# Attention and feed-forward of a vision transformer in one block

## The chip, the cores and the metric

The kernel runs on one core of a Trainium2 chip. The time is the device time of one execution in microseconds (us); the kernel before took 4535.41 us as the median of three runs (4531.63 to 4535.84). A core has TensorE (PE, matrix products; PEld are its weight loads), VectorE (DVE), ScalarE (ACT), GpSimd (POOL) and SyncE (SP, which here issues DMAs). Each engine works through its own instructions in order, and waits on semaphores where it needs another's result.

## The reference

A batch of 64 images of 224x224x3, float32 throughout. D = 192, 12 heads in both attentions, NT = 196 tokens to an image.

```python
# tokens: the image and four shifted crops of it, in patches of 16x16, times W
concat = jnp.concatenate([images] + [_crop_shift_pad(images, oh, ow) for oh, ow in offsets], axis=-1)
h = x @ W + b
# attention over _layernorm(h), 12 heads of 64, with relative positions in keys and values
attn = jnp.einsum('bhqd,bhkd->bhqk', q, k) * scale
attn = attn + jnp.einsum('bhqd,qkd->bhqk', q, r_p_k) * scale
attn = jax.nn.softmax(attn, axis=-1)
out = jnp.einsum('bhqk,bhkd->bhqd', attn, v) + jnp.einsum('bhqk,qkd->bhqd', attn, r_p_v)
h = h + out @ proj_w.T + proj_b
# feed-forward over _layernorm(h): the 29 tokens with the lowest scores get attention, the others a mix
normed = _ln(hidden_states, g1, b1)
scores = jax.nn.sigmoid(jnp.einsum('bld,d->bl', normed, Wr) + br)
_, idx = jax.lax.top_k(-scores, k)
...
merged = jnp.where(attn_mask[..., None], attn_out, mix_out)
h2 = hidden_states + merged
ffn = jax.nn.gelu(_ln(h2, g2, b2) @ W1 + bf1, approximate=False) @ W2 + bf2
h = h + h2 + ffn
```

## The kernel before

There are four stages, each a block of its own with one program per engine; a block ends when all its engines are done. `tokenizer` makes the tokens, `attention_weights` prepares the weights, `attention` and `feed_forward` do what their names say. Between stages the tokens lie in HBM (`h_by_class`, `h_attended`).

`attention` goes through 8 groups of 8 images, each 12 heads: 96 heads to a group, 768 in all. Every engine's program is written out over `STEPS`, one step `t` per head, plus 8 steps in which the pipeline empties. In a step TensorE makes the logits of head `t` (`make_logits`), turns the probabilities of head `t - 2` (`turn`) and weighs the values of head `t - 3` (`weigh`); on odd steps it projects a pair of heads of the next image (`project`). VectorE takes the negated maxima, ScalarE the exponentials, VectorE the reciprocals, POOL multiplies (L1036), and VectorE copies the turned probabilities out of PSUM (`take_pT`, L1099). On even steps the result of a pair is copied out twice: the 64 output rows by ScalarE (`take_out`, L966 and L967), the 32 rows of sums by VectorE (`take_sums`, L1105). The sums go through HBM (`sums_out`, `sums_in`), are sorted on POOL (`sort_sums`) and give the values' share of relative positions.

Beside the heads of group g stands the rest of the work of its neighbours, at fixed steps of the group: the products with the sums of group g - 1 (`x_values`, every second step from 10, added by VectorE in `add_values`), their transposes (`x_out`, steps 41 to 48), the input transposes of group g + 1 (`x_in`, 49 to 56) and its bias products (`x_bias`, every second step from 58). All go through one PSUM bank, `X0`. The scores of group g - 1 for the router are finished in `router_scales` on POOL (step 69: a power, three small operations, a second power, one more) and ranked from step 77 on: transpose (`rank_in`), four rounds of maxima, choice, order and score on VectorE, transpose back (`rank_out`, step 91), `rank_tables`.

The last group has no next group beside which its rest could stand. After the 768 heads, TensorE does its 16 `x_values` over all eight banks and its `x_out`; VectorE then does the residual, the statistics and the scores, POOL the router's scales, and then the ranking runs, all one behind the other. Only then does the block end. `feed_forward` begins with 15 vector and 8 weight loads on ScalarE's queue, products that turn the norms' offsets into weight rows (`weight_rows`, L1459 and L1462), scaling on VectorE (`weight_scales`), and then works in steps, one per image, in a pipeline of four parts (a: normalize, keys, values, query; b: attention of the chosen tokens; d: mix and merge; c: the two large products). L1500 is the first transpose of part a, L1474 the logits of part b.

## Time and profile before

| What | Value |
|---|---|
| median of three runs | 4535.41 us |
| the profiled execution | 4540.12 us, its span 4538.3 us |
| mean granted TensorE clock | 0.978 |
| busy: TensorE, VectorE, ScalarE, POOL | 95%, 59%, 38%, 25% |
| tokens and weights | 0 to 303 us |
| attention: heads, then the last group's rest | 344 to 3201 us, to 3268 us |
| feed-forward: to its first transpose, to its end | 3301 us, 4538 us |
| TensorE on one head: logits, turn, weigh | 0.66, 0.34, 0.66 us |
| one projection; a value or bias product | 2.2 us; 1.4 to 1.7 us |
| VectorE: maxima, copy of turned probabilities, four copies of a projection | 0.56, 0.56, 1.45 us |
| POOL: normalization of a head; sorting of an image's sums | 0.84 us; 1.0 us |
| a group of 8 images in the loop | 362 us |

The table's last five lines are read from timelines of the loop. A busy share is a mean over stages; what a change is worth is read from TensorE's waits in the stage that it touches. The granted clock is 1.00 at TensorE's full 2.4 GHz and 0.50 at 1.2 GHz. An instruction's line, as L1036, is that of the kernel before; all of SBUF's tiles of these stages are parts of one tensor, `arena`, so its name tells little.

### The profile page before, as it was taken

What the parts mean: (1) busy time and instruction counts of PE and PEld (TensorE: products, weight loads), DVE (VectorE), ACT (ScalarE), POOL (GpSimd) and SP (SyncE); (2) the same over time, 40 slices, a digit from 0 to 9 for tenths busy, and PEclk for the clock granted to TensorE, in tenths of its full rate; (3) what the DMA queues carried; (4) which work ended last, traced back from release to release, by engine and by line L of the source; (5) the groups of instructions that cost most, each with busy time, mean ns of one, the idle gap of its engine ahead of it and who ended that gap; (6) DMA issues with size and microseconds to landing.
All of it is one profiled execution on the core that took longest, in us unless ns stands there. A gap on an engine that the chain in (4) does not pass through costs nothing. (4 is left out here: it accounts for less than half of the span.)

```text
span 4538.3 us, 86950 instructions
## 1 busy us (share of the span) xinstructions
PE 4327.7 (95%) x30948; PEld 4212.0 (93%) x30948; DVE 2679.2 (59%) x7388; ACT 1733.5 (38%) x5674; POOL 1138.0 (25%) x1557
## 2 busy tenths in 40 slices
PE   6969999999999999999999999998489999999999
PEld 6959999999999999999999999998489999999999
DVE  3127667767767767776776776677444444444444
ACT  0014443443444344344344344333034444444443
POOL 0002222222222232232223222223122222222222
PEclk9979999999999999999999999999789999999999
DMA  7733121112112112012111111111201101001010
GB/s 219 214 86 74 32 51 28 36 42 41 33 38 47 31 36 52 20 39 50 25 44 47 28 36 44 30 33 26 55 28 29 29 28 28 28 28 29 29 29 22
DMA packets 243716, 209.07 MB, mean 46 GB/s; under 512 B 52100, under 2 KB 229481, under 8 KB 242928
## 3 DMA queue, kind: packets, MB, share of 16 engines
q1 hardware_dynamic: 224754, 187.43, 17.0%
q10 hardware_dynamic: 17500, 11.83, 0.9%
q0 software_dynamic: 1056, 4.45, 0.4%
q8 instruction: 248, 4.06, 0.4%
q14 instruction: 158, 1.29, 0.1%
HBM read 135.05 MB, written 68.56 MB: 45 GB/s over the span
## 5 line engine op out<-in xcount | busy, mean ns | idle before, releaser
L1036 POOL TENSOR_TENSOR arena<-arena 98x392 f32<-98x392 f32 x768 | 645.6, 841 | 2116.1 <-DVE arena L1094 2115.8
L951 ACT ACTIVATE arena<-banks,arena 98x196 f32<-98x196 f32 x1536 | 638.0, 420 | 1074.3 <-DVE arena L1089 1073.8
L858 PE MATMUL banks<-arena,sb_vx 98*96 98x196 f32 x3072 | 643.1, 332 | 0.4 <-ACT arena L967 0.4
L828 PE MATMUL banks<-sb_kx,arena 96*98 96x196 f32 x3072 | 642.4, 331 | 0.2 <-issue 0.2
L1089 DVE TENSOR_REDUCE arena<-banks 98x2 f32<-98x392 f32 x768 | 430.8, 561 | 161.4 <-PE banks L828 148.1
L828 PEld LDWEIGHTS banks<-sb_kx,arena 96*98 96x98 f32 x3072 | 464.3, 165 | 5.1 <-issue 0.7
L858 PEld LDWEIGHTS banks<-arena,sb_vx 98*96 98x96 f32 x3072 | 445.2, 165 | 5.8 <-issue 0.5
L1099 DVE COPY arena<-banks 98x392 f32<-98x392 f32 x768 | 426.4, 555 | 23.0 <-PE banks L837 22.4
L837 PE MATMUL banks<-sb_ident,arena 98*98 98x98 f32 x3072 | 390.3, 249 | 36.6 <-POOL arena L1036 21.5
L1082 DVE COPY arena<-banks 64x196 f32<-64x196 f32 x384 | 135.8, 354 | 452.5 <-PE banks L812 452.4
L837 PEld LDWEIGHTS banks<-sb_ident,arena 98*98 98x98 f32 x3072 | 323.8, 128 | 82.8 <-POOL arena L1036 53.8
L811 PE MATMUL banks<-arena,sb_qkv_lo 96*128 96x196 f32 x1536 | 384.4, 331 | 1.6 <-ACT arena L939 0.9
L812 PE MATMUL banks<-arena,sb_qkv_hi 97*128 97x196 f32 x1536 | 382.1, 329 | 0.0
L944 ACT COPY sb_vx<-banks 98x256 f32<-98x256 f32 x384 | 143.0, 372 | 567.9 <-PE banks L819 567.9
L951 ACT ACTIVATION_READ_ACCUMULATOR arena<-banks,arena 98x1 f32 x1536 | 301.7, 196 | 0.0
L818 PE MATMUL banks<-sb_qkv_lo,arena 96*98 96x128 f32 x1536 | 293.5, 272 | 0.0
L819 PE MATMUL banks<-sb_qkv_hi,arena 97*98 97x128 f32 x1536 | 293.4, 272 | 0.0
L811 PEld LDWEIGHTS banks<-arena,sb_qkv_lo 96*128 96x128 f32 x1536 | 276.3, 192 | 4.3 <-DVE sb_kx L1085 1.9
L812 PEld LDWEIGHTS banks<-arena,sb_qkv_hi 97*128 97x128 f32 x1536 | 274.7, 190 | 0.0
L1593 PE MATMUL banks<-arena 128*98 128x192 f32 x1536 | 270.3, 326 | 0.7 <-ACT arena L1664 0.7
L867 PE MATMUL banks<-arena,sb_proj 128*96 128x196 f32 x1536 | 266.4, 328 | 0.8 <-ACT arena L967 0.8
L1719 POOL TENSOR_TENSOR arena<-arena 98x2 f32<-98x2 f32 x64 | 46.8, 732 | 861.7 <-DVE arena L1876 861.7
(240 smaller groups left out, 8278.9 us busy)
## 6 DMA issues: line engine op xcount, KB each, us to landing
arena<-in_xI SPq DMA_DIRECT2D x72, 384.0 KB, 4.8
bias_rows<-arena SPq DMA_DIRECT2D x32, 588.0 KB, 4.0
arena<-bias_rows SPq DMA_DIRECT2D x256, 73.5 KB, 2.7
sum_rows<-arena SPq DMA_DIRECT2D x256, 73.5 KB, 2.5
arena<-sum_rows SPq DMA_DIRECT2D x128, 147.0 KB, 2.5
arena<-h_attended SPq DMA_DIRECT2D x128, 147.0 KB
arena<-h_by_class SPq DMA_DIRECT2D x224, 72.0 KB
h_attended<-arena SPq DMA_DIRECT2D x64, 147.0 KB
```

Of the source, the lines that this page charges most:

```text
L811: mm(out, w["qkv_lo"][:, cols], xT_lo(g)[:, i, :], start=True, stop=False)
L812: t = mm(out, w["qkv_hi"][:, cols], xT_hi(g)[:, i, :], start=False, stop=True)
L818: mm(out, xT_lo(g)[:, i, c * TC:(c + 1) * TC], w["qkv_lo"][:, cols], start=True, stop=False)
L819: t = mm(out, xT_hi(g)[:, i, c * TC:(c + 1) * TC], w["qkv_hi"][:, cols], start=False, stop=True)
L828: t = mm(psum[0:TC, L0 + k % 2, c * NT:(c + 1) * NT], qx[0:KQ, h, c * TC:(c + 1) * TC], kx[0:KQ, h, :], start=True, stop=True)
L837: t = nc.tensor.transpose(psum[0:TC, T0, kc * NT + c * TC:kc * NT + (c + 1) * TC], prob[0:TC, k % 3, c, kc * TC:(kc + 1) * TC], w["ident"] ...
L858: t = mm(psum[0:KQ, bank_of(pair_use(u)), (k % 2) * NT:(k % 2 + 1) * NT], vx[0:TC, kc, k % H1, :], pT[0:TC, k % 2, kc, :], start=(kc == 0) ...
L951: e = nc.scalar.activation(prob[0:TC, k % 3, c, :], psum[0:TC, L0 + k % 2, c * NT:(c + 1) * NT], ACT.Exp, bias=nmax[0:TC, k % 3, c:c + 1], ...
L1036: tt(pr, pr, prec[0:TC, k % 3].rearrange("p (c o) -> p c o", o=1).broadcast_to([TC, 2, NT]), ALU.mult).then_inc(prob_ok, 1)
L1089: v.tensor_reduce(nmax[0:TC, k % 3], psum[0:TC, L0 + k % 2, 0:2 * NT].rearrange("p (c n) -> p c n", c=2), AX.X, ALU.max, negate=True).then ...
L1099: v.tensor_copy(pT[0:TC, k % 2], psum[0:TC, T0, 0:2 * NT].rearrange("p (c n) -> p c n", c=2)).then_inc(pT_ok, 1)
L1593: t = mm(psum[0:TC, U1, c * D:(c + 1) * D], gT[:, t3, c * TC:(c + 1) * TC], W2[:, t3, :], start=(t3 == 0), stop=(t3 == FT - 1))
```

## The change

Both stages share one block. `feed_forward` no longer opens a block of its own; it is called first and returns a `Stage` of functions that `attention` calls.

1. The 22 loads of weights and vectors are issued by SyncE at steps 51 to 72 of the last group (`load_weight`), the weight rows are made by TensorE at steps 82 to 88 and taken by VectorE a step later (`prepare_tensor`, `prepare_vector`). The scaling (`vector_first`) is VectorE's, behind the last projection's copy, in front of the last group's additions.
2. TensorE's program goes from the last `x_out` to feed-forward's first transpose, behind a wait for the last residual. The last group's statistics, scores and ranking are `late(s)` functions at the end of feed-forward steps 2 to 33 (images 56 to 63 need them at step 55); its two transposes are replaced by small DMAs through HBM. The rows of the last group are loaded for the residual at step 88 instead of after the loop.
3. In the loop the ranking of group g stands in group g + 2, at steps 13 to 37 of it, in eleven stages two steps apart (group 6: at steps 79 to 103 of the last group). POOL's router work is cut in three (steps 70, 74, 76). Sums are sorted on even steps. The copy of the sums moves from VectorE to ScalarE, into `take_out`. VectorE's additions, ranking stages and statistics stand ahead of its copies of a projection; the input statistics come at odd steps from 3 and their use from 25.
4. Feed-forward's tiles get other places, `arena` grows by the tiles that attention keeps, and in `tokenizer` three semaphores become one and the bias load is waited for with the fifth weight.

POOL's program in a middle group, heads 64 to 80, before: L1036 normalizes, L1029 and L1030 sort an image's sums, L1007 and L1015 are the powers.

```order
L1029 COPY arena<-arena 96x2
L1030 COPY arena<-arena 96x2x195
L1007 TENSOR_TENSOR arena<-arena,sb_mhalf 98x16
L1009 TENSOR_TENSOR arena<-arena 98x16
L1011 TENSOR_TENSOR arena<-arena 98x16
L1013 TENSOR_TENSOR arena<-arena,sb_eps 98x16
L1015 TENSOR_TENSOR arena<-arena,sb_mhalf 98x16
L1017 TENSOR_TENSOR arena<-arena 98x16
L1036 TENSOR_TENSOR arena<-arena 98x392 x2
L1021 TENSOR_TENSOR arena<-arena 98x16
L1036 TENSOR_TENSOR arena<-arena 98x392 x9
```

After: L1118 normalizes, L1111 and L1112 sort, L1087 and L1097 are the powers.

```order
L1118 TENSOR_TENSOR arena<-arena 98x392 x6
L1111 COPY arena<-arena 96x2
L1112 COPY arena<-arena 96x2x195
L1087 TENSOR_TENSOR arena<-arena,sb_mhalf 98x16
L1089 TENSOR_TENSOR arena<-arena 98x16
L1091 TENSOR_TENSOR arena<-arena 98x16
L1093 TENSOR_TENSOR arena<-arena,sb_eps 98x16
L1118 TENSOR_TENSOR arena<-arena 98x392 x4
L1097 TENSOR_TENSOR arena<-arena,sb_mhalf 98x16
L1099 TENSOR_TENSOR arena<-arena 98x16
L1118 TENSOR_TENSOR arena<-arena 98x392 x2
L1103 TENSOR_TENSOR arena<-arena 98x16
```

The six router operations stood in a row before two normalizations; now four stand before four normalizations, and two before two.

TensorE's program at the end of attention before: L757 to L765 are value products, L778 output transposes, L789 and L801 the ranking's, L1459 and L1462 the weight rows, L1500 the first transpose of feed-forward.

```order
L763 MATMUL banks<-arena,sb_pv_a 96x8
L765 MATMUL banks<-arena,sb_pv_b 96x8
L778 MATMUL banks<-sb_ident,arena 98x96 x32
L789 MATMUL banks<-sb_ident,arena 8x98 x2
L801 MATMUL banks<-sb_ident,arena 98x8 x6
L558 UNCONDITIONAL_BRANCH
L1451 UNCONDITIONAL_BRANCH
L1459 MATMUL banks<-arena 98x192 x8
L1462 MATMUL banks<-arena 97x384 x4
L1500 MATMUL banks<-arena 98x98 x4
L1524 MATMUL banks<-arena 96x196
```

After: L822 to L830 are value products, L843 the output transposes, L1722 the first transpose of feed-forward.

```order
L828 MATMUL banks<-arena,sb_pv_a 96x8
L830 MATMUL banks<-arena,sb_pv_b 96x8
L843 MATMUL banks<-sb_ident,arena 98x96 x32
L1722 MATMUL banks<-sb_ident,arena 98x98 x4
L1746 MATMUL banks<-arena 96x196
L1747 MATMUL banks<-arena 96x196
L1746 MATMUL banks<-arena 96x196
L1747 MATMUL banks<-arena 96x196
L1754 MATMUL banks<-arena 98x192
```

Ranking, block ends and weight rows have gone from between them.

SyncE's program at the end of the loop before, from the sums of image 61: L585 stores sums, L574 loads bias rows, L600 loads sums, L644 stores the router's table, L635 loads the residual's rows.

```order
L585 DMA sum_rows<-arena 96x1x196 x2
L574 DMA arena<-bias_rows 16x6x196 x2
L600 DMA arena<-sum_rows 96x2x196 x2
L585 DMA sum_rows<-arena 96x1x196 x2
L644 DMA router_stats<-arena 98x160
L585 DMA sum_rows<-arena 96x1x196 x2
L600 DMA arena<-sum_rows 96x2x196 x2
L635 DMA arena<-h_by_class 12x8x192 x7
L635 DMA arena<-h_by_class 6x8x192
L635 DMA arena<-h_by_class 1x8x192
```

After, from the last bias load: L598 loads bias rows, L659 the residual's rows, L624 the sums of image 62.

```order
L598 DMA arena<-bias_rows 16x6x196 x2
L659 DMA arena<-h_by_class 12x8x192 x7
L659 DMA arena<-h_by_class 6x8x192
L659 DMA arena<-h_by_class 1x8x192
L659 DMA arena<-h_by_class 6x8x192
L659 DMA arena<-h_by_class 1x8x192
L659 DMA arena<-h_by_class 12x8x192 x7
L659 DMA arena<-h_by_class 6x8x192
L659 DMA arena<-h_by_class 1x8x192
L659 DMA arena<-h_by_class 6x8x192
L659 DMA arena<-h_by_class 1x8x192
L624 DMA arena<-sum_rows 96x2x196 x2
```

The 22 loads of rows now precede the loads of the last two images' sums.

```diff
+    def sort_at(j):
+        return sums_at(j) + (3 if sums_at(j) % 2 else 4)
+    def rank_at(g):
+        return (g + 2) * NH + 13 if g < NG - 2 else (g + 1) * NH + 79
+    STAGES = ("low", "top", "top", "top", "top", "above", "tied", "order", "score", "sum", "share")
...
         def _(sp):
+                n = at(t, NG - 1, 51, 1, ffn.LOADS)
+                if n is not None:
+                    sp.wait_ge(h2_ok, GROUP * (NG - 1))
+                    sp.wait_ge(kb_stored[0], 16 * 2 * NG)
+                    sp.wait_ge(kb_stored[1], 16 * 2 * NG)
+                    ffn.load_weight(sp, n)
+                if t - (NG - 1) * NH == 88:
+                    rows_again(NG - 1)
-            rows_again(NG - 1)
-            for i in range(GROUP):
-                rows_out(NG - 1, i)
-            slots_out(NG - 1)
-            router_out(NG - 1)
...
+            router_out(NG - 2)
+            sp.wait_ge(router_stored, 16 * (NG - 1))
+            ffn.load_fields(sp, NG - 2)
...
+            ffn.sync(sp, late, slots_stored, h_out)
         def _(pe):
-                if t - g * NH == RANK_AT and g:
-                    rank_in(g - 1)
-                if t - g * NH == RANK_AT + 14 and g:
-                    rank_out(g - 1)
+                if rank_step(t, 0) is not None:
+                    rank_in(rank_step(t, 0))
+                if rank_step(t, 24) is not None:
+                    rank_out(rank_step(t, 24))
+                n = at(t, NG - 1, 82, 2, 4)
+                if n is not None:
+                    if n == 0:
+                        pe.wait_ge(r_low, 8 * (NG - 2) + 1)
+                    ffn.prepare_tensor(pe, n, X0)
...
-            rank_in(NG - 1)
-            rank_out(NG - 1)
+            pe.wait_ge(h2_ok, GROUP * NG)
+            ffn.tensor(pe)
         def _(act):
             def take_out(u):
...
                 cp(oT[DH1:2 * DH1, u % PAIRS, :], psum[0:DH1, bank, NT:2 * NT]).then_inc(o_ok, 1)
+                p = u % 6
+                cp(qx[DH1:KQ, 2 * p:2 * p + 2, :],
+                   psum[DH1:KQ, bank, 0:2 * NT].rearrange("p (e n) -> p e n", e=2)).then_inc(a_ok, 1)
         def _(pool):
...
                 tt(hsq, hsq, w["eps"][0:TC], ALU.add).then_inc(h2_pow, 1)
+            def router_shares(g):
                 pool.wait_ge(h2_pow, 6 * g + 4)
...
-                if s == 69 and g:
+                if s == 70 and g:
                     router_scales(g - 1)
-                if s == 71 and g:
+                if s == 74 and g:
+                    router_shares(g - 1)
+                if s == 76 and g:
                     router_products(g - 1)
         def _(dve):
-                if t >= 4 and t % 2 == 0 and (t - 4) // 2 < TOTAL // 2:
-                    take_sums((t - 4) // 2)
+                g = group_at(t)
+                n = at(t, g, VB_AT + 1, 2, JOBS)
+                if n is not None and g:
+                    add_values(g - 1, n)
...
+                for m in range(1, len(STAGES)):
+                    if rank_step(t, 2 * m) is not None:
+                        rank_stage(rank_step(t, 2 * m), m)
+                statistics(t, g)
                 j, p = (t - 5) // H1 + 1, (t - 5) % H1 // 2
                 if t >= 5 and t % 2 == 1 and j < nimg:
                     take_qk(j, p)
...
+            dve.wait_ge(y_psum, nimg)
+            dve.wait_ge(a_moved_a, 32 * nimg)
+            dve.wait_ge(a_moved_b, 32 * nimg)
+            ffn.vector_first(dve)
             for j in range(JOBS):
                 add_values(NG - 1, j)
             for i in range(GROUP):
                 residual(NG - 1, i)
+            def late(s):
+                i = s - 2
+                if 0 <= i < GROUP:
+                    h2_statistics(NG - 1, i)
+                    h2_moment(NG - 1, i)
+                    h2_product(NG - 1, i)
...
+            ffn.vector(dve, late)
```

The new function that makes the weight rows:

```python
    def prepare_tensor(pe, n, bank):
        if n == 0:
            pe.wait_ge(row_ready, 5)
            pe.wait_ge(weights_loaded, 16 * WEIGHTS)
        else:
            pe.wait_ge(w_taken, n)
        if n < 2:
            for e, name in enumerate((("Wk", "Wv"), ("Wq", "Wmq"))[n]):
                for f in range(2):
                    t = mm(psum[0:KA, bank, e * D:(e + 1) * D], bmat[:, f], W[name][0:HF, f], start=(f == 0), stop=(f == 1),
                           skip_group_check=True)
        else:
            for f in range(2):
                t = mm(psum[0:KB1, bank, 0:F // 2], b2mat[:, f], W1[0:HF, f, (n - 2) * F // 2:(n - 1) * F // 2],
                       start=(f == 0), stop=(f == 1))
        t.then_inc(w_psum, 1)
```

## Rows read from the trace of the kernel before

**Rows 1.** The page's busy line (busy us, share of the span, instructions).

```profile
PE 4327.7 (95%) x30948; PEld 4212.0 (93%) x30948; DVE 2679.2 (59%) x7388; ACT 1733.5 (38%) x5674; POOL 1138.0 (25%) x1557
```

**Rows 2.** Busy time by stretch: stretch, length, busy us per engine, clock, DMA share, GB/s.

```profile
1425.00:1665.00 240.00, 238.40 (x1820) 231.59 (x1819) 176.62 (x507) 96.38 (x375) 63.16 (x78) 1.00 0.16 34
3301.00:3342.00 41.00, 35.40 (x185) 32.16 (x186) 13.69 (x35) 10.11 (x28) 9.07 (x16) 0.75 0.10 29
3342.00:4538.00 1196.00, 1191.04 (x8136) 1184.51 (x8136) 526.22 (x1372) 539.80 (x1119) 333.84 (x552) 1.00 0.10 28
```

**Rows 3.** Timelines 3150 to 3310 (start, us, instruction, count, idle before): SyncE's queue, VectorE, TensorE.

```profile
3174.62 0.94 SPq L600 DMA_DIRECT2D arena<-sum_rows  x2
...
3200.40 12.01 SPq L635 DMA_DIRECT2D arena<-h_by_class  x22
...
3230.38 3.81 DVE L1136 TENSOR_TENSOR arena<-banks,arena 98x384 f32<-98x384 f32 x8 [0.70 <-PE banks L778]
...
3254.96 0.49 PE L789 MATMUL banks<-sb_ident,arena 98*8 98x98 f32 x2 [22.38 <-POOL arena L1021]
...
3285.68 5.30 PE L1459 MATMUL banks<-arena 96*98 96x192 f32 x16 [20.27 <-DMA arena<-in_Wm]
3290.82 2.74 PE L1462 MATMUL banks<-arena 96*97 96x384 f32 x8
3301.09 0.86 PE L1500 MATMUL banks<-arena 98*98 98x98 f32 x4 [7.53 <-DVE arena L1803]
```

**Rows 4.** TensorE's waits, 345 to 3190 (line, releaser: us, times, longest).

```profile
PE banks L837 <- POOL arena L1036: 21.2, 7, 4.3
PE banks L837 <- DVE arena L1099: 13.1, 27, 2.0
PE banks L789 <- issue: 8.3, 6, 1.4
PE banks L778 <- DVE arena L1127: 8.1, 7, 1.2
```

**Rows 5.** Timeline 1299 to 1312, POOL and TensorE.

```profile
1299.70 2.90 POOL L1007 TENSOR_TENSOR arena<-arena,sb_mhalf 98x16 f32<-98x16 f32 x1
...
1301.12 0.83 PE L858 MATMUL banks<-arena,sb_vx 98*96 98x196 f32 x4
...
1307.65 0.89 PE L837 MATMUL banks<-sb_ident,arena 98*98 98x98 f32 x4 [2.82 <-POOL arena L1036]
...
1308.34 1.51 PE L858 MATMUL banks<-arena,sb_vx 98*96 98x196 f32 x4
```

**Rows 6.** Busy time in 16 us around the wait for POOL, three groups of seven.

```profile
1304.00:1320.00 16.00, 13.18 (x67) 12.28 (x66) 5.51 (x16) 4.02 (x15) 5.47 (x7) 0.68 0.01 2
...
2758.00:2774.00 16.00, 13.18 (x94) 12.52 (x93) 7.19 (x19) 5.46 (x21) 6.87 (x8) 0.89 0.15 42
3112.00:3128.00 16.00, 11.74 (x62) 10.78 (x61) 7.06 (x19) 4.48 (x18) 7.31 (x10) 0.79 0.00 1
```

**Rows 7.** Groups by form (count, busy us, mean ns): VectorE in the loop, ScalarE in feed-forward.

```profile
L1105 DVE COPY arena<-banks 32x392 f32<-32x392 f32 x381 | 214.9, 564 | 15.7 <-PE banks L858 3.9
...
L1659 ACT COPY arena<-banks 98x392 f32<-98x392 f32 x61 | 29.6, 486 | 6.0
```

**Rows 8.** The fill: busy time of one stretch, and TensorE's timeline 3301 to 3345.

```profile
3318.00:3328.00 10.00, 10.00 (x45) 9.44 (x43) 2.24 (x6) 1.70 (x3) 2.34 (x5) 0.50 0.06 15
...
3316.80 0.57 PE L1524 MATMUL banks<-arena 96*96 96x196 f32 x2 [2.02 <-ACT arena L1659]
...
3342.61 1.49 PE L1474 MATMUL banks<-arena 96*116 96x196 f32 x8
```

**Rows 9.** TensorE's waits in the last group, 2865 to 3200.

```profile
PE banks L837 <- DVE arena L1099: 9.4, 11, 2.0
```

**Rows 10.** Timeline 3335 to 3342, POOL and VectorE.

```profile
3335.76 1.17 POOL L1723 TENSOR_TENSOR arena<-arena 116x588 f32<-116x588 f32 x1
3335.82 1.51 DVE L1882 TENSOR_SCALAR arena<-arena 98x192 f32<-98x192 f32 x2 [0.77 <-POOL arena L1719]
```

1174 lines of the change are left out of this document (633 added, 541 removed).

## The prediction

> **What bounds the kernel now.** I read the page's busy shares first, then the busy time by stage, then TensorE's own waits, and last the timeline around the longest of them. TensorE is busy for 95% of the span [rows 1], so a gain can only be time in which it waits or runs at its lower clock. The stages differ. A stretch inside an attention group has 238.4 us of TensorE work in 240 us at the full clock; feed-forward, 3342 to 4538, has 1191.0 in 1196 at 1.00; the fill of feed-forward's pipeline, 3301 to 3342, stands at a mean clock of 0.75 [rows 2]. Before that fill there is a hole. The last transposes of attention are followed by a wait of 22.38 us, then one image later in the program's order come the weight products at 3285.68, after a wait of 20.27 us for a weight's DMA, and the first transpose of feed-forward starts only at 3301.09 [rows 3].
>
> The loop of attention hides smaller waits: 21.2 us in 7 waits for POOL's normalization, 13.1 us in 27 for VectorE's copy of the transposed probabilities, 8.3 us at the ranking's transpose, 8.1 us at the first output transpose [rows 4]. The timeline shows the first kind. POOL's router step begins with a power of 2.90 us (a second one follows), its next normalizations end late, TensorE waits 2.82 us, and the weighing that takes 0.83 us elsewhere then takes 1.51 us [rows 5]. That is the second price: in the 16 us around this wait the granted clock is 0.68, in two more groups 0.89 and 0.79 [rows 6]. Seven groups have such a stretch (0.79 four times, 0.68 twice, 0.89 once); between them the clock is 1.00. The time lost is 16 us times what is missing to 1: 4 x 3.36 + 2 x 5.12 + 1.76 = 25.4 us. Waits of 1.2 to 1.4 us did not pull the clock down.
>
> **The junction.** The program after the change has no barrier, no ranking and no weight products between the last output transpose and feed-forward's first transpose (TensorE's pieces above). What ends last there is VectorE's residual: eight additions from 3230.38 for 3.81 us, to 3234.19 [rows 3]. The new wait is for the eighth of them. The first images' loads, the weight scaling (3295.36 to 3300.3 before, about 5 us) and the memsets go to VectorE at about 3202, behind the last output copy, while TensorE works on the first eight value products, which have eight banks and wait for nobody; VectorE then catches up at 0.6 us for each product of 1.4. So I cost them at nothing; without that cover they would cost their 5 to 6 us. One thing is late: the copy of the value sums moves from VectorE to ScalarE, behind two copies. A ScalarE copy of 98x392 takes 0.486 us, and the VectorE copy took 0.564 [rows 7]; starting 0.64 us later, it shifts the whole tail by about 0.65 us. First transpose at 3234.2 + 0.65 + 0.1 = 3235.0 instead of 3301.1: **-66.1 us**. Its bounds: -68 if the tail doesn't shift, -60 if VectorE's 6 us show.
>
> **The fill.** Before, the ten microseconds from 3318 on are wholly busy at a clock of 0.50, after a wait of 2.02 us for the copy of the second image's transpose; the third step starts at 3342.61, 41.5 us after the first [rows 8]. The first seven microseconds ran at half clock too, with some 5.3 us busy. If TensorE comes in warm, 2.6 + 5.1 = 7.7 us go. The wait for the copy stays, at the full clock even a little longer (about 2.35 us), between the 2.0 us that kept the clock in group 7 [rows 9] and the 2.82 that lost it, so I take half of one relapse of 3.4 us off: **-6 us** (0 to -9.5).
>
> **The loop of attention.** POOL's router step is cut in three (POOL's pieces above). Before, a normalization, the sorting of an image's sums (1.0 us) and 6.9 us of router work stood in a row after an odd head, in front of the normalization of the even head 70, which was due at once. Now sorting and the first part, 1.0 + 3.9 us, follow an even head; an odd head's transpose is due one long pair later. From the table's durations, counted from the even head's start: TensorE spends 1.66 us on an even head and 3.87 on an odd one, and a bias product of 1.5 on even ones in groups 1 to 6. POOL has normalized head 70 at 3.75, sorted at 4.8, done its router part at 8.7 and normalized head 71 at 9.5. TensorE asks for it two heads later, after the logits of head 73: at 3 + 3.87 + 3.16 + 0.66 = 10.8 in groups 1 to 6, so no wait, and at 1.66 + 3.87 + 1.66 + 0.66 = 7.85 in group 7, where 1.7 us remain. So 21.2 - 1.7: **-19.5 us**; and with no wait over 2 us the clock stays up: **-25.4 us**. Both together run from 0 (another wait of that length takes its place) to -46.6.
>
> The ranking goes two groups later, beside value products, in steps two heads apart. Its first transpose now waits for an addition that VectorE does ahead of its four copies of queries and keys, instead of ScalarE's copy after a projection: **-8.3 us**. The same reordering lets the first output transpose find its addition done: **-8.1 us**. Each is bounded by its row and zero. Of VectorE's 13.1 us I take 5 off: 9.4 us of them lie in 11 waits of the last group [rows 9], where the statistics of the group before (1.5 us in a pair of heads) and the ranking have no other product beside them; VectorE's pair sheds the sums' copy, 0.56 us, but the statistics stay: **-5 us** (-13 to +5).
>
> ScalarE takes over that copy 384 times. In a pair of heads it does 2.4 us of exponentials, 0.64 of output copies, 0.37 of values, and now 0.49: under 4 of at least 5.5 us, and 5.9 of 6.4 where it also takes two input transposes. The next exponential is put off by some 0.35 us, and what follows it, the reciprocal, waits for VectorE's four copies for over 1 us longer. No cost.
>
> **What is added.** The weight products now stand in the last group. Before they took 5.30 us at half clock and 2.74 us at full [rows 3]: 2.65 + 2.74 = **+5.4 us** on TensorE, which is full there. SyncE issues the last group's 22 residual loads ahead of the sums of image 62 (SyncE's pieces). They took 12.01 us of issuing; the sums' load went out at 3174.62 [rows 3], so it now goes out near 3186.7, lands 2.5 us later, and POOL, which needed it at 3188.4, holds one normalization: **+1.5 us** (0 to 7, the latter if POOL asks earlier). The ranking of group 6 now ends in the last heads, where no projection is left and TensorE's pair is 3.3 us against VectorE's 2.6 + 0.75 to 1.7: **+2 us**. The statistics of group 1 come at head 3 instead of 10, when its rows, issued until 363.0, have only just landed: **+0.7**. Later bias rows after ScalarE's copy: **+0.5**. The last group's ranking and its small DMAs lie beside images 0 to 30 of feed-forward; VectorE is 44% busy there, and they end 22 steps before image 56 needs them: 0.
>
> The Trainium skill speaks against that last zero. What the trace shows first: the two normalizing instructions of VectorE take 1.51 us beside POOL's 1.17 us multiplication [rows 10]. The Trainium skill's page "SBUF — State Buffer", section "SBUF: two separate sides", has the reason: VectorE in a two-port mode and GpSimd lock a shared port pair and "the other fully blocks". The trace agrees. By that rule POOL's two late powers could each hold VectorE for up to 2.9 us, of which some 2.2 us are slack before the next transposition of probabilities, so, as an estimate, the sum would be 1.4 us worse.
>
> **The sum.** -66.1 - 6 - 19.5 - 25.4 - 8.3 - 8.1 - 5 + 5.4 + 1.5 + 2 + 0.7 + 0.5 = -128.3 us. The profiled execution took 4540.1 us (span 4538.3), 4.7 above the median of 4535.4; its clock stretches and waits are those of the program, so I take the difference off the median: **4407 us**.
>
> **The rivals.**
> - *The loop gives nothing.* The junction is shortened, but new waits among the value products (ranking, input statistics and additions all precede VectorE's copies there) take the place of the old, with their clock stretches. For it: in the heaviest pair VectorE has 7.3 us against TensorE's 7.25. Against: its backlog falls on copies that are due only two heads later. Time: 4535.4 - 66.1 - 6 + 10.1 = 4473 us.
> - *Half of it.* One new wait of 2 to 3 us in each of groups 2 to 7, with 3.4 us of clock: 6 x 6 = 36 us, so 4443 us.
> - *Slower: ScalarE becomes the releaser.* The copy of the sums stands between two exponentials in every pair. If each pair of heads got longer by it, that is 384 x 0.372 (a ScalarE copy of 98x256) to 0.486 = 143 to 187 us, and the kernel would come out at 4535.4 - 128.3 + 143 to 187 = 4550 to 4594 us. It decides from 128.3 / 384 = 0.33 us per pair. Against it: ScalarE is not among TensorE's large releasers in the loop [rows 4].
> - *A cold fill.* Many short waits in the fill keep the clock at half for all of it: 26 us of work at 1.2 GHz instead of 2.4, and the fill lasts about 51 us instead of 35: 4407 + 15 = 4422 us. The Trainium skill's page "TensorE: Matmul & The Clock Gate", section "A second HAM failure mode: psum-queue depth-cycling", says that micro-idles between groups of matmuls make the clock oscillate. Rows 8 agree for this fill; by that rule alone this case would be the likeliest.
> - *It doesn't do what it says:* a wait in the last group (weights, rows of group 6's ranking on SyncE's queue) leaves the gap half open. Weights are issued over 22 heads, 80 us; nothing speaks for it.
>
> **How the numbers follow.** Forecast 70%, with its own range 4392 to 4420; half of the loop's gain 10%; none of it 8%; cold fill 8%; ScalarE 2%; the junction half open 2%. The low end, 4386, is the forecast with -68, -9.5 and all of VectorE's waits; the high end, 4445, takes in the cold fill and the half gain. What a measurement can tell from no change here is about 0.2%, 9 us. All cases but ScalarE's are faster by more: faster 0.97, same 0.01, slower 0.02.
>
> **What would show it.** TensorE's first feed-forward transpose directly behind the last output transpose, with a wait under 3 us between them, some 66 us earlier against the loop's end; no wait for POOL over 2 us in the loop, and a clock of 1.00 in every group; the weight products at full clock between heads 82 and 88 of group 7; the groups' period 352 us instead of 362; TensorE's work in feed-forward still 19 us an image. The forecast is wrong if ScalarE's copy of the sums is named as a releaser of TensorE's logits or exponentials, if clock stretches remain in the groups, or if the fill exceeds 42 us.

## The result, and the profile after

The changed kernel takes 4385.98 us (median of four runs, 4380.68 to 4387.03) against 4535.62 us for the kernel before in the same job: a ratio of 0.9666, 95% interval 0.9649 to 0.9682. The forecast was 4407 us, and the low end of its range, 4386, lies 0.02 us above the median, so the gain was larger than the whole range allowed. The direction and most terms held; one term was far too small.

The profiled execution of the changed kernel has a span of 4378.9 us, 159.4 less than before. Its page (busy us, share of the span, instructions; then the granted clock in 40 slices):

```profile
PE 4277.0 (98%) x30940; PEld 4194.4 (96%) x30940; DVE 2456.0 (56%) x7004; ACT 1911.5 (44%) x6058; POOL 1144.4 (26%) x1557
...
PEclk9979999999999999999999999999999999999999
```

TensorE is now busy for 98% of the span, against 95% [rows 1]. Busy time by stretch (stretch, length, busy us of TensorE, its weight loads, VectorE, ScalarE and POOL, clock, DMA share, GB/s): more than a whole group of the loop, the junction, the fill, feed-forward.

```profile
940.00:1350.00 410.00, 410.00 (x3119) 402.24 (x3117) 259.11 (x749) 201.02 (x720) 115.52 (x143) 1.00 0.18 39
...
3097.00:3143.00 46.00, 38.18 (x341) 35.48 (x339) 27.27 (x70) 5.04 (x17) 6.50 (x15) 0.96 0.19 48
3143.00:3183.00 40.00, 34.12 (x187) 31.13 (x186) 14.56 (x38) 10.10 (x28) 9.30 (x16) 0.79 0.12 35
3183.00:4379.00 1196.00, 1190.69 (x8133) 1184.24 (x8131) 546.38 (x1462) 537.39 (x1120) 348.51 (x559) 1.00 0.11 28
```

The loop runs without a gap at a clock of 1.00; feed-forward is as it was, 1196 us at full clock [rows 2]; the fill still has slow clock in it. TensorE's waits in the loop and the tail behind it (340 to 3140; line, releaser: us, times, longest), the four largest:

```profile
PE banks L904 <- POOL arena L1118: 3.8, 3, 1.5
PE banks L934 <- ACT arena L1042: 1.3, 1, 1.3
PE banks L822 <- DVE arena L1325: 1.2, 1, 1.2
PE banks L878 <- ACT arena L1011: 0.9, 1, 0.9
```

Against [rows 4], POOL's 21.2 us are 3.8, of which 1.0 lies before the last logits, in the last group, and the waits at the ranking's transpose and the first output transpose are gone. A middle group takes 349.9 us; before it took 361 to 364, and 352 were forecast. The junction (timeline: start, us, instruction, idle before): the last output transposes, the last residual, feed-forward's first transposes, its first projection.

```profile
3138.07 2.85 PE L843 MATMUL banks<-sb_ident,arena 96*98 96x96 f32 x32 [0.74 <-DVE arena L1210]
3142.59 0.54 PE L1722 MATMUL banks<-sb_ident,arena 98*98 98x98 f32 x4 [1.66 <-DVE arena L1219]
3143.70 0.94 PE L1746 MATMUL banks<-arena 96*96 96x196 f32 x2 [0.58 <-ACT arena L1863]
```

Between the first two stands a wait of 1.66 us, where 68.5 us passed before [rows 3]. TensorE still runs at full clock there (the first transposes take 0.54 us, against 0.86 at half clock before), and then the clock falls: the projection takes 0.94 us here and 0.55 at full clock.

Where the 159.4 us of the two traces lie, read from the first and last instruction of each stage:

| Stage | before, us | after, us | difference |
|---|---|---|---|
| to attention's first logits | 350.1 | 353.8 | +3.8 |
| first to last logits (768 heads) | 2839.6 | 2743.4 | -96.1 |
| last logits to the first tail value product | 14.4 | 16.7 | +2.4 |
| value products and output transposes of the tail | 28.6 | 26.9 | -1.7 |
| to feed-forward's first transpose | 68.5 | 1.7 | -66.9 |
| fill, to the third image's logits | 41.5 | 40.3 | -1.2 |
| the rest | 1195.7 | 1196.0 | +0.4 |

For the loop about -60 us were forecast, and it gave -96. The starts of the logits put this down to heads (numbered inside a group of 96; sums over the eight groups):

| Heads | what stands there | after less before, us |
|---|---|---|
| 0 to 40 | value products; ranking now; input statistics | -9.4 |
| 41 | first output transpose | -9.5 |
| 42 to 71 | output statistics, bias products | -8.8 |
| 72, 73 | POOL's router step and the clock | -46.2 |
| 77 | ranking's first transpose before | -10.6 |
| 78 to 95 | ranking before; weight products in group 7 now | -11.7 |

### The profile page after: what moved, and what is told of

Read it like the earlier page. It is cut to its first block and busy times, and to the rows that moved or that the text cites. A ratio compares the mean times of both kernels' runs of the same rounds, so it can differ in the third digit from the quotient of the medians.

```text
span 4378.9 us, 86966 instructions
## 1 busy us (share of the span) xinstructions
PE 4277.0 (98%) x30940; PEld 4194.4 (96%) x30940; DVE 2456.0 (56%) x7004; ACT 1911.5 (44%) x6058; POOL 1144.4 (26%) x1557
## 5 line engine op out<-in xcount | busy, mean ns | idle before, releaser
L1118 POOL TENSOR_TENSOR arena<-arena 98x392 f32<-98x392 f32 x768 | 644.4, 839 | 2022.1 <-DVE arena L1184 2021.9
L895 PE MATMUL banks<-arena 96*98 96x196 f32 x3072 | 638.1, 329 | 0.0
L925 PE MATMUL banks<-arena 98*96 98x196 f32 x3072 | 635.5, 329 | 0.8 <-DVE arena L1189 0.8
L895 PEld LDWEIGHTS banks<-arena 96*98 96x98 f32 x3072 | 461.8, 164 | 4.6 <-issue 0.8
L925 PEld LDWEIGHTS banks<-arena 98*96 98x96 f32 x3072 | 440.5, 163 | 5.5 <-issue 0.9
L878 PE MATMUL banks<-arena 96*128 96x196 f32 x1536 | 381.8, 329 | 1.6 <-ACT arena L1011 0.9
L879 PE MATMUL banks<-arena 97*128 97x196 f32 x1536 | 380.8, 328 | 0.0
L885 PE MATMUL banks<-arena 96*98 96x128 f32 x1536 | 293.6, 272 | 0.0
L886 PE MATMUL banks<-arena 97*98 97x128 f32 x1536 | 293.4, 272 | 0.0
L878 PEld LDWEIGHTS banks<-arena 96*128 96x128 f32 x1536 | 273.6, 190 | 4.1 <-DVE arena L1175 1.9
L879 PEld LDWEIGHTS banks<-arena 97*128 97x128 f32 x1536 | 273.0, 189 | 0.0
```

The lines of the kernel that those rows point to most:

```text
L878: mm(out, w["qkv_lo"][:, cols], xT_lo(g)[:, i, :], start=True, stop=False)
L879: t = mm(out, w["qkv_hi"][:, cols], xT_hi(g)[:, i, :], start=False, stop=True)
L885: mm(out, xT_lo(g)[:, i, c * TC:(c + 1) * TC], w["qkv_lo"][:, cols], start=True, stop=False)
L886: t = mm(out, xT_hi(g)[:, i, c * TC:(c + 1) * TC], w["qkv_hi"][:, cols], start=False, stop=True)
L895: t = mm(psum[0:TC, L0 + k % 2, c * NT:(c + 1) * NT], qx[0:KQ, h, c * TC:(c + 1) * TC], kx[0:KQ, h, :], start=True, stop=True)
L925: t = mm(psum[0:KQ, bank_of(pair_use(u)), (k % 2) * NT:(k % 2 + 1) * NT], vx[0:TC, kc, k % H1, :], pT[0:TC, k % 2, kc, :], start=(kc == 0) ...
```

## Experiments

Each kernel ran beside the kernel before; a ratio is to that. "Loop" is the time from the first to the last logits in the trace, beside that of the changed kernel or, for the two runs built from the kernel before, beside that kernel's.

**One. POOL's router work in a row again.**

```diff
-        return sums_at(j) + (3 if sums_at(j) % 2 else 4)
+        return sums_at(j) + 3
-                if s == 70 and g:      # scales; shares at 74, products at 76
+                if s == 69 and g:      # scales and shares; products at 71
```

> The changed kernel with POOL's router work in one row again, at head 69, and the sorting of an image's sums behind the same head as before. The forecast has 19.5 us of waits and 25.4 us of clock for it: +45 us, about 4431, with a wait of over 2 us for POOL and a clock below 1.00 in each group from 1 to 7. Theory B (POOL's row cost more than its wait and the mean clock say, the extra 36 us of the loop are mostly here): +55 to +80 us. Theory A (the rest is VectorE's order): +38 to +50 us, and heads other than 72 and 73 stay as they are in the changed kernel.

Measured 4426.5 us, 0.9754 (0.9741 to 0.9768): +40.5. The loop is 44.8 us longer, 45.1 of it in heads 72 and 73 and nothing in any other. Its wait and two of its clock rows around it:

```profile
PE banks L904 <- POOL arena L1118: 21.1, 7, 4.2
```

```profile
1294.00:1310.00 16.00, 13.19 (x90) 12.57 (x89) 6.74 (x19) 5.43 (x21) 8.43 (x11) 0.89 0.01 2
1649.00:1665.00 16.00, 13.19 (x67) 12.36 (x66) 4.32 (x11) 4.66 (x17) 7.47 (x10) 0.71 0.00 1
```

The 21.2 us and the low clock of [rows 4, 6] are back. The forecast's 44.9 us for this part stand, and theory B falls.

**Two. The copy of the value sums.** Back on VectorE in the changed kernel, and moved to ScalarE in the kernel before.

```diff
-                cp(qx[DH1:KQ, 2 * p:2 * p + 2, :], psum[DH1:KQ, bank, 0:2 * NT])    # ScalarE, take_out
+                take_sums((t - 4) // 2)    # VectorE, behind take_pT
```

> The changed kernel with the copy of the value sums back on VectorE, ahead of its additions, as it was before. The forecast took 5 us for all of VectorE's waits and nothing for ScalarE, so by it this kernel loses 3 to 6 us against the changed kernel (about 4390). Theory A (the loop gave 36 us more than forecast because VectorE's own order held TensorE in many short waits that TensorE's rows of waits don't show): the copy, 0.56 us on VectorE in each pair of heads, is one of these, and the kernel loses 10 to 25 us (4396 to 4411), spread evenly over the groups. Theory B (the extra gain is POOL's and the clock's alone): 0 to 3 us. In the trace: the period of groups 1 to 6 goes from 349.9 to 350.5 by the forecast, to 351.2 or more by A.

> The kernel before with this one part alone: the copy of the value sums on ScalarE. By the forecast: 3 to 6 us faster than before, no slower. Theory A: 10 to 25 us faster, evenly over the groups. The rival of the forecast by which ScalarE holds TensorE in every pair: 143 us slower.

Measured 4386.1 us (0.9658, 0.9645 to 0.9671) and 4536.5 us (0.9996, 0.9987 to 1.0005). In the changed kernel the copy's place makes no difference. In the kernel before the total shows none either, but its interval, -6 to +2 us, leaves room for what the trace has: head 86 is 0.7 us shorter in each of seven groups, 5.0 us in all, and nothing else moves but heads 72 and 73, by 8.2 us, where the same seven waits for POOL drew 34 us of half clock instead of 51. ScalarE has room, and 215 us less of VectorE bought 5 us at the most.

**Three. VectorE's order inside a step.** The old order in the changed kernel, and the new one alone in the kernel before.

```diff
+                if t >= 5 and t % 2 == 1 and j < nimg:
+                    take_qk(j, p)          # and take_y
                 add_values(g - 1, n)
+                residual(g - 1, n)
...
-                    take_qk(j, p)          # and take_y, residual; were behind ranking and statistics
```

> The changed kernel with VectorE's order of before in each step: the four copies of queries and keys and the output copies ahead of the additions of value products, the residual, the ranking and the statistics. The forecast has 8.3 us for the ranking's transpose and 8.1 us for the first output transpose: +16 us, about 4402, in the heads where these stand. Theory A: additions behind the copies also delay the next copies of probabilities, and the kernel loses 20 to 40 us, part of it spread over all heads with a value product (10 to 41). Theory B: at most 16 us. A third possibility, that the ranking's new place has already taken these waits away: under 4 us.

> The kernel before with this one part alone: VectorE's order inside a step as the change has it (additions of value products, ranking, statistics, then the four copies of queries and keys, the output copies and the residual). By the terms of the forecast: 8.1 us at the first output transpose and 5 us of VectorE's waits, 13 us less than before (about 4525), and the ranking's transpose in its old place keeps its wait. Theory A, now in the form that the reversed order cost 85 us in the changed kernel: in the old kernel it is worth what heads 10 to 41 and 57 to 71 gained, 28 us (about 4510). Theory C (the order matters only because the ranking now stands beside value products): under 12 us.

Measured 4470.6 us (0.9858, 0.9843 to 0.9873), +84.6 us, twice what even theory A said; and 4494.2 us (0.9905, 0.9891 to 0.9919), 43 us less than before. The second one's loop is 48.4 us shorter: 14.4 in heads 10 to 40, 9.5 in head 41, 7.5 in 57 to 71, 7.2 in 78 to 95, and 9.5 in 72 and 73, where shorter stretches of half clock happened to stand (34 us in all against 51). So the order alone is worth 39 us in the kernel before, and head 77 keeps its wait to 0.1 us. I had costed it at 8 to 13.

**Four. Which piece of the order.** The additions of value products alone behind the copies, then the ranking and the statistics alone.

```diff
-                    add_values(g - 1, n)   # ahead of ranking, statistics, take_qk
+                    add_values(g - 1, n)   # behind take_qk and take_y
```

> The changed kernel with only the additions of value products behind VectorE's four copies and the output copies, as before; ranking and statistics stay ahead of them. The full old order cost 87 us in the trace: 61 in heads 10 to 40, 11 in head 41, 8 in heads 57 to 71. Theory A1 (the addition is what TensorE waits for, since the next value product needs its one bank back): heads 10 to 41 lose most of their 72 us here, 50 to 72 us in all. Theory A2 (the ranking's and the statistics' instructions are, one stage behind the copies delays the next stage and the transpose that asks for it): this kernel loses 15 to 25 us, the 1.7 us of heads 10 to 40 that group 1, which has no ranking, lost, and the 1.5 us of head 41.

> The changed kernel with only the ranking's stages and the statistics behind the copies; the additions stay ahead. Theory A1: 10 to 25 us, of it 6 in heads 57 to 71 of the last group and 5 in group 0. Theory A2: 55 to 70 us. If this kernel and the one with the additions behind sum up to well under 87 us, the two costs need each other: additions and ranking stand in the same heads, and either fits behind the copies alone.

Measured 4439.3 us (0.9777, 0.9764 to 0.9791), +53.3, and 4406.6 us (0.9703, 0.9690 to 0.9717), +20.6; the loops are 58.5 and 23.8 us longer, 82 of the whole order's 87. The additions are the larger part, as theory A1 has it; the ranking and statistics alone cost 10.6 us in heads 10 to 40 and 8.4 in heads 57 to 71. Timeline of VectorE and TensorE with the additions behind (the second and fourth of the copies, the addition, the ranking's transposes back):

```profile
1530.40 0.36 DVE L1173 COPY arena<-banks 64x196 f32<-64x196 f32 x1
...
1531.14 0.36 DVE L1175 COPY arena<-banks 64x196 f32<-64x196 f32 x1
1531.54 0.97 DVE L1208 TENSOR_TENSOR arena<-banks,arena 96x480 f32<-96x480 f32 x1
...
1532.66 0.43 PE L868 MATMUL banks<-sb_ident,arena 8*98 8x8 f32 x6 [1.78 <-DVE arena L1208]
```

And in the changed kernel, one group earlier:

```profile
1162.26 0.98 DVE L1208 TENSOR_TENSOR arena<-banks,arena 96x480 f32<-96x480 f32 x1
...
1163.72 0.36 DVE L1172 COPY arena<-banks 64x196 f32<-64x196 f32 x1
...
1164.42 0.46 PE L868 MATMUL banks<-sb_ident,arena 8*98 8x8 f32 x6
```

A product's bank is free only when VectorE has added it. The copies can't start before TensorE has projected: counted from the head's logits, they start at 3.3 us with the addition ahead of them and at 3.2 us without. So the addition costs them 0.1 us, while behind them it comes 2.9 us later (4.7 us against 1.8), and the next user of the one bank waits for it: here the ranking's transposes for 1.78 us. The ranking now asks for this bank among the value products, and that is part of why the old order cost more in the changed kernel than before. With the whole old order, groups 2 to 6, which have a ranking there, are 12.1 to 12.3 us longer each, and group 1, which has none, 4.2; the ranking's two transposes wait 19.1 us for an addition.

**Five. The ranking in its old place**, under the new order.

```diff
-        return (g + 2) * NH + 13 if g < NG - 2 else (g + 1) * NH + 79
+        return (g + 1) * NH + (77 if g < NG - 2 else 79)    # stages one head apart in groups 0 to 5
```

> The changed kernel with the ranking of groups 0 to 5 in its old place: from head 77 of the next group on, one stage a head, beside bias products; VectorE's order and all else as changed. The last two groups' rankings stay as changed. By the forecast (8.3 us at the ranking's transpose, of which the order takes a part): +0 to +8 us against the changed kernel. Theory A: heads 77 to 95 lost 22 us by that place, since a stage a head puts up to 2 us of small VectorE work ahead of one copy of probabilities; by the place alone +15 to +22 us (4401 to 4408). If the order alone had cured it: 0 to 3 us.

Measured 4396.5 us (0.9687, 0.9672 to 0.9702), +10.5. The loop is 10.5 us longer in head 77 and 3.5 in heads 78 to 95, and 4.4 shorter in heads 10 to 40. The transpose in the old place waits for ScalarE's bias copy (8.6 us in 6 waits), whatever VectorE's order: head 77 was the place.

**Six. The last group's late work ahead of the images.**

```diff
+            pe.wait_ge(ffn.late_fields, 2)
             ffn.tensor(pe)
-            ffn.vector(dve, late)
+            for s in range(-2, nimg + 4):
+                late(s)
+            ffn.vector(dve, lambda s: None)     # likewise ScalarE, POOL, SyncE
```

> The changed kernel with the last group's statistics, router work and ranking ahead of feed-forward instead of beside its images: TensorE waits for their end before its first transpose. Weights, constants and the scaling stay where the change puts them. If the junction's 67 us were this work and its barrier, it gives back 45 to 60 us (4431 to 4446), and a wait of that length stands before the first transpose. If they were the weights' fetching and preparation (from 3285.68 to 3301.09 before, and the wait ahead of it), it gives back 30 us or less. Beside images the work was costed at 0; then all that comes back here was hidden, and the period of an image in the first forty images of feed-forward should shorten by nothing.

Measured 4433.3 us (0.9774, 0.9759 to 0.9789), +47.3. TensorE's wait at the junction:

```profile
PE banks L1729 <- DVE arena L1441: 49.3, 1, 49.3
```

It is 47.7 us longer than the changed kernel's 1.66, and the rest behind the fill is 1196.0 us in both: beside images this work is free. The 47.7 us are not its share of the junction's 66.9, though. In this form the scores go to the ranking through HBM, and VectorE waits for them:

```profile
3175.68 0.26 DVE L1270 TENSOR_SCALAR arena<-arena 8x196 f32<-8x196 f32 x1 [16.80 <-DMA arena<-last_scores]
```

Of that wait 9.3 us follow POOL's last router operation. The kernel before went over TensorE instead; its statistics and ranking end at 3265.9, 33.3 us behind the last output transposes, and feed-forward's first instruction on VectorE follows:

```profile
3265.72 0.18 DVE L1229 TENSOR_SCALAR arena<-arena 98x16 f32<-98x16 f32 x1
3268.06 0.22 DVE L1891 MEMSET arena<- 1x192 f32 x1 [2.15 <-PEq L558]
```

From there to the first transpose at 3301.1 pass the other 35 us: the block's end and the fetching and preparation of weights. So the junction was two parts of about the same size, and the change took away both.

**Seven. Products in TensorE's waits around the fill.** They are read by nobody.

```diff
+            pe.wait_ge(h2_ok, GROUP * (NG - 1) + 1)
+            for _ in range(2): mm(psum[0:128, 0, 0:2 * D], w["ident"], ...)
             pe.wait_ge(h2_ok, GROUP * NG)
...
             if live(a): a_turn(a, r)
+            if s in (0, 1): ...    # one product of 128 columns, two of 320
```

> The changed kernel with matrix products that nobody reads in TensorE's waits around feed-forward's start: two of 384 columns behind the last output transposes, while VectorE adds the residual, one of 128 columns behind the first image's transposes and two of 320 behind the second's. If the half clock of the 13.7 and 3.4 us from 3143.8 on comes from the waits before it, as the forecast's fill has it, it goes, and the fill shortens by 6 to 8 us (about 4379). The rival: the fill is bound by its chain of copies and not by TensorE's clock, and the kernel gains under 2 us or loses what the products take, up to 1 us.

Measured 4377.1 us (0.9643, 0.9629 to 0.9656), 8.9 less than the changed kernel; the slowest of its five runs is faster than the fastest of the changed kernel's four. The fill takes 34.8 us instead of 40.3, with 6.8 us of it still at half clock instead of 17.1. One profile's fill is no firm number: in the eleven profiles whose fill is the changed kernel's, word for word, it took 36.2 to 44.0 us (mean 40.7), in the three with that of the kernel before 41.5 to 47.8 (mean 45.2), each with its own stretches of half clock, and two of the eleven had only 6.8 us of it and took 36.2 without extra products. One of the longest, that of the kernel with the sums on VectorE, by stretch:

```profile
3154.00:3164.00 10.00, 8.00 (x27) 6.98 (x26) 1.01 (x3) 2.49 (x9) 3.80 (x7) 0.50 0.12 38
3164.00:3174.00 10.00, 9.51 (x41) 8.66 (x41) 3.04 (x8) 1.53 (x3) 0.00 (x0) 0.50 0.07 19
```

**Eight. The tokenizer's bias.**

```diff
-            sp.dma_start(bias, ...).then_inc(w_loaded[4], 16)
+            sp.dma_start(bias, ...).then_inc(bias_loaded, 16)    # waited for ahead of finish
```

> The changed kernel with the tokenizer's bias on a semaphore of its own again, waited for ahead of the first addition of it and not together with the fifth weight. The logits of attention began 3.8 us later in the changed kernel than before, which the forecast didn't have. Theory D: the fifth weight sum waits 1.2 to 1.9 us for the bias row, and all that follows shifts: 2 to 4 us faster, and the first logits at 350 to 352. Rival E: the shift comes from the phase in which loads and stores of the tokenizer meet, and varies from run to run: no difference beyond 1 us in the times.

Measured 4382.7 us (0.9657, 0.9644 to 0.9671), which overlaps the changed kernel's interval. First logits at 350.8. With the bias apart, five profiles (three of them of the kernel before or built from it) have them at 348.5 to 354.2, mean 351.2; with it joined, eleven have 351.5 to 356.1, mean 354.3. The trace of the changed kernel names the joined wait:

```profile
27.05 1.36 DVE L225 TENSOR_TENSOR arena<-arena 128x1152 f32<-128x1152 f32 x1 [6.15 <-DMA arena<-in_tokb]
```

This third addition of weights starts at 25.1 to 25.3 us in the five profiles with the bias apart and at 26.4 to 27.7 in the eleven with it joined. So the joined wait is shown, with 1.1 to 2.6 us. Whether it is what moves the first logits is not settled: their means are 3 us apart, and their values overlap.

**Nine. The last heads.** The residual loads behind image 62's sums, and group 6's ranking a stage a head.

```diff
-                if t - (NG - 1) * NH == 88:
+                if t - (NG - 1) * NH == 90:
                     rows_again(NG - 1)
```

```diff
+                    if t == rank_at(NG - 2) + m:
+                        rank_stage(NG - 2, m)
```

> The changed kernel with the last group's 22 residual loads two heads later on SyncE, behind the load of image 62's sums instead of ahead of it. The forecast has 1.5 us for it (0 to 7): the sums' load goes out at about 3083 instead of 3094.66, POOL sorts them early, and the wait of 1.22 us for POOL at 3098.08 in the last group goes; 1.2 to 1.5 us less in that group's end. Rival: the wait stays, since VectorE's ranking makes it, and nothing changes. In the total it is at the edge of what can be measured, so the trace decides.

> The changed kernel with the ranking of group 6 a stage a head instead of a stage every two heads, so that it ends at head 89 of the last group, while projections still stand on TensorE, and not at head 99. The forecast has 2 us for its lying in the last heads; the trace shows a wait of 1.54 us at 3101.78 behind a reciprocal of 1.37 us. By the forecast that wait goes, 1 to 2 us less. Rival: stages a head apart meet the weight products and the four copies on VectorE at heads 82 to 89, and 1 to 4 us come back there, as one stage a head did beside bias products.

Measured 4386.1 us (0.9667, 0.9654 to 0.9680) and 4381.2 us (0.9664, 0.9650 to 0.9678): no difference in the time. In the changed kernel the sums' load stands behind the 22 rows, POOL waits for it, and TensorE for POOL:

```profile
3082.09 12.40 SPq L659 DMA_DIRECT2D arena<-h_by_class  x22
3094.66 0.81 SPq L624 DMA_DIRECT2D arena<-sum_rows  x2
...
3096.46 0.56 DVE L1296 TENSOR_TENSOR_SCAN arena<-arena 8x196 f32<-8x196 f32 x1
...
3097.48 0.18 POOL L1111 COPY arena<-arena 96x2 f32<-96x2 f32 x1 [1.46 <-DMA arena<-sum_rows]
...
3099.31 0.55 PE L904 MATMUL banks<-sb_ident,arena 98*98 98x98 f32 x4 [1.22 <-POOL arena L1118]
```

With the sums' load first, POOL no longer waits for it, but the wait stays, with another cause:

```profile
3098.06 1.06 POOL L1112 COPY arena<-arena 96x390 f32<-96x390 f32 x1
...
3098.44 1.12 DVE L1296 TENSOR_TENSOR_SCAN arena<-arena 8x196 f32<-8x196 f32 x1
...
3101.23 0.51 PE L904 MATMUL banks<-sb_ident,arena 98*98 98x98 f32 x4 [1.17 <-DVE arena L1189]
```

VectorE's scan begins inside POOL's sorting and takes 1.12 us instead of 0.56. With the denser ranking the wait of 1.54 us went; the one before it grew to 1.67, and the wait ahead of the tail's first product from 1.24 (for VectorE's last piece of ranking) to 2.75 (for POOL's sorting of the last sums). No time came back in heads 82 to 89.

The way from the last logits to that product took 15.8 us with the denser ranking and 19.2 with the sums first, against 16.7. That says little, for the changed kernel's 16.7 hold 3.4 us of half clock, and four more profiles with the same last heads took 17.6 to 19.1 with 6.8 to 10.2 us of it.

**Ten. Four of these edits together** (warm fill, bias apart, sums first, denser ranking).

> The changed kernel with four edits together: the products that keep TensorE busy in the fill's waits, the tokenizer's bias on its own semaphore, the residual loads behind image 62's sums, and group 6's ranking a stage a head. Singly they measured 4377.1, 4382.7, 4386.1 and 4381.2 us beside 4386.0. If the first two add up, as they lie in different stages (3.3 to 4 us in the tokenizer, 5.4 us in the fill), 4372 to 4376. The last two each took one wait in the last heads away and found another in its place: with sums early, VectorE's scan of 0.56 us ran beside POOL's sorting and took 1.12; with the ranking early, POOL waited 2.17 us for the sums. Together neither should stay: the waits at about 3098 and 3102 (1.2 and 1.5 us) are both gone, 2 to 3 us less by the theory of two causes in series. Rival: a third takes their place, and the last heads keep 1 us or more of waits.

Measured 4372.9 us, 0.9622 (0.9608 to 0.9635): the fastest of all, its interval below the changed kernel's. The fill ran at full clock throughout and took 32.8 us:

```profile
3143.00:3153.00 10.00, 8.61 (x58) 7.69 (x58) 2.27 (x6) 2.06 (x5) 0.00 (x0) 1.00 0.31 96
3153.00:3163.00 10.00, 8.07 (x57) 7.38 (x57) 3.22 (x9) 3.49 (x12) 3.81 (x7) 1.00 0.06 16
```

The interval still overlaps that of the warm fill alone (0.9629 to 0.9656), so what the other three edits add is not shown. In the last heads the waits of 1.2 and 1.5 us became 0.3 and 0.7, but the wait ahead of the tail's first product grew. In the changed kernel and in this one:

```profile
3113.99 0.39 PE L822 MATMUL banks<-arena,sb_pv_a 96*96 96x104 f32 x2 [1.24 <-DVE arena L1325]
```

```profile
3112.78 0.39 PE L823 MATMUL banks<-arena,sb_pv_a 96*96 96x104 f32 x2 [2.99 <-POOL arena L1117]
```

TensorE's waits between last logits and this product are 5.3 us in both. In the kernel before, the changed one and both with the denser ranking, the product starts 0.4 us behind the end of POOL's sorting of the last sums (L1117 here), so what is saved ahead of it is waited for here. The rival holds. The 1.6 us by which this way is shorter (15.1 against 16.7) are the changed kernel's half clock, which is missing here. The first logits came at 354.2, so the bias gave nothing in this profile.

## Why the prediction was right and where it failed

- **Junction, -66.1: right.** -66.9, with its wait under 3 us. Experiment six shows that the late ranking beside images costs nothing, as forecast: the rest behind the fill is the same 1196.0 us without it. The prediction's estimate of 1.4 us by the Trainium skill's page "SBUF — State Buffer" did not come, and the trace doesn't agree with the way the page was used: four normalizing instructions of VectorE begin beside POOL's two late powers (from 3345.6 and 3364.6, 2.9 us each) and take 0.37 us, as they do with POOL idle. Against the kernel before, the rest is 0.4 us longer, from something else that no run isolates.
- **Fill, -6: near it in the mean, not in its trace.** -1.2 between the two profiles, -4.5 between the means of eleven and of three. TensorE does come in warm, but the forecast let it stay so except for half a relapse: behind the wait of 1.66 us for the residual and the next of 0.58 the clock is at half for 13.7 us from 3143.8 on. With products in the waits the forecast's 35.5 us came, and less: 34.8, and 32.8 in the one profile with no half clock at all. That the waits are the cause rests on these two profiles and on the medians.
- **POOL and the clock, -44.9: right.** -46.2 in heads 72 and 73, and 45.1 back when undone. No half clock is left in the groups, and of the 1.7 us that were to remain in group 7, 1.0 does. There is luck in the size: two more profiles with the seven waits for POOL had 34 us of half clock in the loop instead of 51, which is worth 8.5 us less.
- **The ranking's first transpose, -8.3: right, somewhat small.** -10.6 in head 77. Its wait was for ScalarE, and the new place took it away, not VectorE's order.
- **First output transpose, -8.1: right, small.** -9.5, by the order alone.
- **VectorE's waits, -5: the step that failed.** "Of VectorE's 13.1 us I take 5 off" allowed for the copies of probabilities only. Heads 10 to 40, 57 to 71 and 78 to 95 gave 30 us, although the last hold 5 us of added work, and experiments three and four show VectorE's order as the cause: 39 us in the kernel before, 85 in the changed one. The order made short waits for VectorE's additions, and I had put nothing down for those. I read TensorE's waits by its products [rows 4]; the profile models a product's end, and a short wait between two products is hidden by it. All of the products' rows from first to last logits sum to 53 us. The weight loads' rows of the same stretch of the kernel before (350 to 3190) have more:

```profile
PEld banks L837 <- POOL arena L1036: 52.3, 57, 4.6
PEld banks L757 <- DVE arena L1125: 13.0, 35, 0.4
PEld banks L778 <- DVE arena L1127: 9.5, 7, 1.4
PEld banks L789 <- issue: 9.4, 6, 1.6
```

  With the small ones they are 91 us, and the changed kernel's 5. The loop is 96.1 us shorter in spite of 5.4 us of added weight products, and 25.6 us of it are the clock, so 76 us of waits went. The products' rows lost 51 us, the loads' rows 85: the truth lies between them. The same holds for the new order alone in the kernel before: 40 us without the clock, 20 by products, 47 by loads. L757's 13.0 us in 35 waits are the addition of value products, a releaser that the product rows don't name at all; in the kernel before with the new order this row is gone and POOL's is down to 29.5. So even a forecast that took every row of products in full would have fallen short. The low end of the range is no help either: 4386 is said to be the forecast with -68, -9.5 and all of VectorE's waits, but these give 4393.6. The rival that stood on ever new waits among value products had the place right and the sign wrong.
- **ScalarE's copy, 0: right.** Experiment two: ScalarE holds up nothing in either kernel.
- **Weight products, +5.4: right.** Heads 82, 84 and 88 of group 7 are 1.3 us longer each, and head 86 by 1.5 more than in other groups.
- **Rows ahead of sums +1.5, ranking in the last heads +2: the number near, by luck.** The way to the tail's first product is 2.4 us longer, but 1.4 of it is the projection at half clock and 0.5 the ranking's transposes. Both waits are there (1.22 and 1.54 us), and they don't add: TensorE's waits on this way sum to 5.3 us, against 5.0 before, and the product follows the last sorting in both. Making both smaller gave nothing (experiment ten).
- **Statistics of group 1, +0.7: fits.** Heads 0 to 9 are 0.7 us longer. **Later bias rows, +0.5:** no run isolates it.
- **Not in the sum:** the tokenizer's +3.8. I took its semaphores for bookkeeping and costed them at nothing without naming a cover.

In sum: -128.3 was forecast and -149.6 came in the medians. The order of VectorE accounts for more than the difference (39 us or more where 8 to 13 were put down); the fill and the tokenizer took some of it back.

## What to carry to other kernels

Read TensorE's short waits by its weight loads as well as by its products before pricing an order of instructions, and take the two as bounds: here the products' rows had 51 and the loads' rows 85 of 76 us. Put on VectorE first what gives a shared bank back, ahead of copies whose source isn't ready yet; here it cost those 0.1 us. Before removing a wait, look for the next one behind it that ends with the same input: two waits removed in the last heads came back in front of the next product. And where a stage starts after short waits, compare it over several profiles, since its clock differs between executions of the same code.

## What the runs showed of the hardware

A scan of VectorE, 8 by 196, took 0.56 us with POOL idle and 1.12 us when it began 0.38 us into a POOL copy of 1.06. It ended 0.44 us behind that copy, nearly as if it had begun where the copy ended. This was seen once. The Trainium skill's page "SBUF — State Buffer", section "SBUF: two separate sides", names this pair: an operation of VectorE with two inputs in SBUF and one of GpSimd that reads SBUF share a port pair, and the later one waits for the whole of the first. The trace agrees, with 0.56 us more for the scan.

Not every POOL instruction holds VectorE so. In feed-forward, normalizing instructions of VectorE (98x192) take 0.37 us with POOL idle, and 1.22 us in 63 cases in which they begin behind POOL's multiplication L1926 (116x588); beside POOL's powers of 2.9 us (98x16) four of them take 0.37 us.

The granted clock of the same code is not the same in two executions: 36.2 to 44.0 us for one fill. In the loop of the kernel before the seven waits for POOL drew 51 us of half clock; the changed kernel with the same waits put back drew 51 us too, split otherwise over the groups: two that follow each other show 0.89 and 0.71. Two other kernels with these seven waits drew 34 us.
